# Second cross-attention of a two-layer decoder: contexts, rows of ones and value padding loaded in the stage before, the row of maxima sent ahead of the expert weights, the output bias added later

## The chip, the cores and the metric

One core of a Trainium2 chip. The metric is the device time of one execution in microseconds (us), the median of several. Engines: PE (TensorE: matmuls; PEld is its weight load), DVE (VectorE), ACT (ScalarE), POOL (GpSimd), and SP (SyncE), whose queue issues the transfers. PE reads and writes through SBUF and PSUM; a transfer (DMA) runs on 16 DMA engines of the core.

## The reference, cut to what matters

Sixteen sequences of 100 tokens of width 128 go through two decoder layers, each of them attention, cross-attention to a context of 1444 rows, and a mixture of experts, with a layer norm after every part. The change touches the second layer's linear attention and its cross-attention:

```
# second layer
q, k, v = x Wq + bq, x Wk + bk, x Wv + bv            # 16 heads of 8
q, k = elu(q) + 1, elu(k) + 1
x = norm(x + (q (k^T v) / (q sum(k) + 1e-6)) Wo + bo)

q = x Wq + bq;  k = ctx Wk + bk;  v = ctx Wv + bv    # ctx: [16, 1444, 128], 16 heads of 8
attn = softmax(q k^T / sqrt(8))
x = norm(x + (attn v) Wo^T + bo)
x = norm(x + mixture_of_experts(x))
```

## The kernel before

The kernel is written as a chain of stages. Each stage is one block with a program for each engine; the stages are parted by a barrier of all engines (line 55 in the profile), and inside one each engine runs its instructions in the written order and waits on semaphores. The stages around the change are, in order: the first mixture; a norm (`norm_tokens`, L94 to L124: statistics on DVE, transposes on PE, evacuation to xT on ACT); `linear_attention`; `project_add` (L563 to L576); a second norm; `cross_attention_1`; the second mixture.

`linear_attention` has programs for PE, ACT and DVE alone. SP and POOL go straight to the barrier.

`cross_attention_1` works through the 16 batches, one after the other, with every engine one batch ahead in its preparations. For a batch it needs:

- the context, transposed, 128 x 1444 (`ctxT`, two buffers, 722 KB each), loaded by SP (`load`, L1980);
- the keys: products of the context (L2027) in three thirds, split by ACT (L2136) and DVE (L2232) into a high and a low part, and then copied by SP into a stack of 96 rows (`stack_keys`, twelve transfers, L1988), one for each group of four heads. Row 97 of the stack (`kstack[u][STACK]`) is all ones;
- the queries: products on PE (L2031 four heads at a time, L2034 all), taken by DVE (L2238, L2244), spread over the heads and stacked by POOL (L2184, L2189, L2193). Row 97 of the query stack is the negated maximum of each query's scores, so that one matmul gives the scores less their maximum;
- the maxima: 39 matmuls in a narrow type (L2060), each reduced by DVE (L2275), then a last reduction (L2279), a turn on PE (L2064), a cast on DVE (L2283), and a transfer of 6.5 KB by SP into row 97 (`send_row`, L1994);
- the values (L2039, L2249) in `v`, 121 x 12 x 16 heads x 16 numbers of which 8 are values, the ninth is one (its product is the sum of the softmax) and seven are zero.

These preparations are called units. Before the loop all units of batch 0 are done on their own (`first_plan`); in the loop the units of the next batch lie between the 24 score steps (L2078 scores, L2163 exponentials on ACT, L2091 products with the values) of this one. PE fills three slots of PSUM with units and goes on when DVE has taken the oldest. DVE's part of a step (`take`) is placed by a plan written out by hand (`plan`, `MAXIMA_BY`): the last maximum and the turn fall in step 21 of 24, and there is no unit in steps 22 and 23.

What is done at the start of the block: SP clears 31 semaphores of the mixture, issues the context of batches 0 and 1, waits for the keys of batch 0, issues their twelve copies, then the weights of the second mixture (`ahead`, six transfers, 4.2 MB, L2001), and then the row of maxima of batch 0. PE waits for the first context ahead of everything, though its first two units read only xT. POOL writes the row of ones of the first stack (1 x 5776 numbers, L2204), does the first query stack, and then writes the second row of ones, and the padding of both value buffers (L2209, L2211). DVE scales the query bias (L2300), clears the maxima (L2301), adds the output bias to all of x (L2302), waits for the three, and takes units. PE waits for ones and padding after `first_plan`.

Of the kernel before, what the change touches and what calls it, by code (L numbers as in the profile page):

```python
# [5 lines left out]
ALU = mybir.AluOpType  # L6
ACT = mybir.ActivationFunctionType
F32 = mybir.dt.float32
BF16 = mybir.dt.bfloat16
F32R = mybir.dt.float32r  # L10
# [3 lines left out]
B, L, D = 16, 100, 128  # L14
T = B * L
S = 1444
CH = 12
SP_FULL = S // CH
SP_MAX = SP_FULL + 1
HEADS = 16  # L20
HD0 = 64
HD1 = 8
# [3 lines left out]
STACK = 3 * 4 * HD1  # L26
# [524 lines left out]
def project_add(nc, k, tag, inT, weight, bias_row, x):  # L551

    with Net(nc) as n:
        prod = n.ps(f"{tag}_prod", 4)
        s_prod, s_bias, s_add = k["project_sems"]
        c = k["projects"]
        k["projects"] = c + 1
        block = n.ctx.enter_context(nc.Block())

        @block.tensor  # L560
        def _(pe):
            for b in range(B):
                t = pe.matmul(prod[0:L, b // 4, (b % 4) * D:(b % 4 + 1) * D], inT[:, b * L:(b + 1) * L],  # L563
                              weight, start=True, stop=True)
                if b % 4 == 3:
                    t.then_inc(s_prod, 1)

        @block.vector
        def _(dve):
            dve.tensor_tensor(x[:, :, :], x[:, :, :], bias_row.unsqueeze(1).to_broadcast([L, B, D]),  # L570
                              ALU.add).then_inc(s_bias, 1)
            dve.wait_ge(s_bias, c + 1)
            for g in range(4):
                dve.wait_ge(s_prod, 4 * c + g + 1)
                xg = x[:, 4 * g:4 * g + 4, :].rearrange("l b d -> l (b d)")
                dve.tensor_tensor(xg, xg, prod[0:L, g, :], ALU.add).then_inc(s_add, 1)  # L576
# [1151 lines left out]

def linear_attention(nc, k, x, xT):

    W = D + 1
    WO = D + HEADS
    with Net(nc) as n:
# [21 lines left out]
        s_turn = n.sem("la_s_turn")  # L1757
        s_te = n.sem("la_s_te")
        s_one = n.sem("la_s_one")
        block = n.ctx.enter_context(nc.Block())  # L1760

        @block.tensor
        def _(pe):
# [93 lines left out]

def cross_attention_1(nc, k, ctxT_d, x, xT, bv_rows, ahead):  # L1860

# [5 lines left out]
    NS = 2 * CH  # L1869
# [4 lines left out]
    VW = 16  # L1874
    TILES = -(-HEADS * L // D)
    THIRDS = [(off(0), off(4)), (off(4), off(8)), (off(8), S)]
    with Net(nc) as n:
        ctxT = [n.sb(f"c1_ctxT{u}", [D, S]) for u in range(2)]
        khigh = n.sb("c1_khigh", [D, S], F32R)
        klow = n.sb("c1_klow", [D, S], F32R)  # L1880
        kstack = [n.sb(f"c1_kstack{u}", [D, 4, S], F32R) for u in range(2)]
        k16 = n.sb("c1_k16", [D, S], BF16)
        v = [n.sb(f"c1_v{u}", [SP_MAX, CH, HEADS, VW]) for u in range(2)]
        qT = n.sb("c1_qT", [D, L])
        qbias = n.sb("c1_qbias", [STACK, 4])
        qall = n.sb("c1_qall", [STACK, 4, L])
# [12 lines left out]
        pvb = n.ps("c1_pvb", 1)  # L1899
        aux = n.ps("c1_aux", SLOTS)  # L1900

        s_ctx = [n.sem(f"c1_s_ctx{u}") for u in range(2)]
        s_unit = n.sem("c1_s_unit")
        s_ufree = n.sem("c1_s_ufree")
        s_ahead = n.sem("c1_s_ahead")
# [12 lines left out]
        s_take = n.sem("c1_s_take")  # L1918
        s_fin = n.sem("c1_s_fin")
        s_one = n.sem("c1_s_one")  # L1920
        s_ones = n.sem("c1_s_ones")
        s_pad = n.sem("c1_s_pad")
        s_half = n.sem("c1_s_half")


# [48 lines left out]
        @block.sync  # L1974
        def _(sp):
            for sem in k["mix_sems"].values():
                sp.sem_clear(sem)

            def load(b, u):
                sp.dma_start(ctxT[u][:, :], ctxT_d[bass.ds(b, 1), :, :].rearrange("b d s -> (b d) s"))\  # L1980
                  .then_inc(s_ctx[u], 16)

            def stack_keys(b, u):

                sp.wait_ge(s_ufree, unit(b - 1, LAST_KEYS) + 1)
                for g in range(4):
                    for part, src in enumerate((khigh, khigh, klow)):
                        sp.dma_start(kstack[u][32 * part:32 * part + 32, g, :].bitcast(F32),  # L1988
                                     src[32 * g:32 * g + 32, :].bitcast(F32)).then_inc(s_stack, 16)

            def send_row(b, u):

                sp.wait_ge(s_ufree, unit(b - 1, TURN) + 1)
                sp.dma_start(qstack[u][STACK:STACK + 1, :].bitcast(F32).rearrange("a (t p) -> a t p", t=TILES),  # L1994
                             neg[:, :].bitcast(F32)).then_inc(s_row, 16)

            load(0, 0)
            load(1, 1)
            stack_keys(0, 0)
            for dst, src in ahead:  # L2000
                sp.dma_start(dst, src).then_inc(s_ahead, 16)  # L2001
            send_row(0, 0)
            with sp.Fori(0, (B - 2) // 2) as i:
                for u in range(2):
                    b = 2 * i + u
                    sp.wait_ge(s_unit, unit(b - 1, LAST_KEYS) + 1)
                    load(b + 2, u)
                    stack_keys(b + 1, 1 - u)
                    send_row(b + 1, 1 - u)
            stack_keys(B - 1, 1)  # L2010
            send_row(B - 1, 1)
            sp.wait_ge(s_ahead, 16 * len(ahead))

        @block.tensor
        def _(pe):
# [100 lines left out]
            pe.wait_ge(s_ctx[0], 16)  # L2116
            for i in first_plan:
                do(-1, 0, i)
            pe.wait_ge(s_ones, 4)
            batches(pe, batch)  # L2120
            for s in range(NS - LAG, NS):
                weigh(B - 1, 1, s)
# [54 lines left out]
        @block.gpsimd  # L2177
        def _(pool):
            def stack_queries(b, u):

                pool.wait_ge(s_ufree, unit(b, QT) + 1)
                if not (isinstance(b, int) and b == -1):
                    pool.wait_ge(s_neg, b + 1)
                pool.tensor_tensor(q16[:, :].rearrange("p (h l) -> p h l", h=HEADS), over_heads(k["head_of"][:, :], L),  # L2184
                                   qT[:, :].unsqueeze(1).to_broadcast([D, HEADS, L]), ALU.mult).then_inc(s_q16, 1)
                pool.wait_ge(s_qhigh, b + 2)
                pool.wait_ge(s_q16, b + 2)
                low = slice(32, 64)
                pool.tensor_tensor(qparts[low, :, :], qall[low, :, :], qparts[low, :, :].bitcast(F32),  # L2189
                                   ALU.subtract).then_inc(s_qlow, 1)  # L2190
                pool.wait_ge(s_qlow, b + 2)
                for g in range(4):
                    t = pool.tensor_tensor(  # L2193
                        qstack[u][0:STACK, 4 * g * L:4 * (g + 1) * L].rearrange("p (h l) -> p h l", h=4),
                        over_heads(k["head_in_four"][0:STACK, :], L),
                        qparts[:, g, :].bitcast(F32).unsqueeze(1).to_broadcast([STACK, 4, L]), ALU.mult)
                t.then_inc(s_qstack, 1)

            def batch(b, u, nth, prep=True, tail=True):
                if prep:  # L2200
                    stack_queries(b, 1 - u)

            def set_ones(u):
                pool.memset(kstack[u][STACK:STACK + 1, :, :].bitcast(F32), 1.0).then_inc(s_ones, 1)  # L2204

            def pad_values(u):

                pool.wait_ge(s_ones, u + 2)
                pool.memset(v[u][:, :, :, HD1:VW], 0.0).then_inc(s_pad, 1)  # L2209
                pool.wait_ge(s_pad, u + 1)  # L2210
                pool.memset(v[u][:, :, :, HD1:HD1 + 1], 1.0).then_inc(s_ones, 1)  # L2211

            set_ones(0)
            pool.wait_ge(s_ones, 1)
            stack_queries(-1, 0)
            pool.wait_ge(s_qstack, 1)
            set_ones(1)
            pad_values(0)
            pad_values(1)
            batches(pool, batch)  # L2220

        @block.vector
        def _(dve):
# [67 lines left out]
            def batch(b, u, nth, prep=True, tail=True):  # L2291
                for s in range(NS):
                    if s == LAG and tail:
                        take_half(b - 1, 1)
                    if s == CH + LAG:
                        take_half(b, 0)
                    for i in planned(s, prep, tail):
                        take(b, 1 - u, i)

            dve.tensor_scalar(qbias[:, :], k["bq2_thrice"][:, :], HD1 ** -0.5, None, ALU.mult).then_inc(s_one, 1)  # L2300
            dve.memset(mx[:, :, :], 0.0).then_inc(s_one, 1)  # L2301
            dve.tensor_tensor(x[:, :, :], x[:, :, :], k["bo2_row"][:, :].unsqueeze(1).to_broadcast([L, B, D]),  # L2302
                              ALU.add).then_inc(s_one, 1)
            dve.wait_ge(s_one, 3)
            for i in first_plan:
                take(-1, 0, i)
            batches(dve, batch)
# [9 lines left out]
def decoder(nc, a, out):  # L2317
    with Net(nc) as n:
# [9 lines left out]
        k = {}  # L2328
# [82 lines left out]
        norm_tokens(nc, "n3", k, x, xT)  # L2411
        with Net(nc) as n2:
            tiles, ahead = expert_weights(n2, 1, F1, 4)
            linear_attention(nc, k, x, xT)
            project_add(nc, k, "p4", xT, k["wo1"][:, :], k["bo1_row"][:, :], x)
            norm_tokens(nc, "n4", k, x, xT)
            cross_attention_1(nc, k, a["ctxT"], x, xT, bv_rows[:, :], ahead)
            mixture(nc, "e1", k, x, xT, *tiles, gated=False, out=out)


# [88 lines left out]
```

## Time and profile before

| | us |
|---|---|
| median of 3 runs | 2624.53 |
| lowest, highest | 2621.89, 2625.08 |
| the profiled execution: its time | 2626.1 |
| its span in the trace | 2624.3 |
| PE busy | 2486.0 (95%) |
| DVE busy | 1682.1 (64%) |
| ACT busy | 1341.8 (51%) |
| POOL busy | 954.7 (36%) |

The mean granted clock of PE is 0.951 of full speed. The time of the profiled execution is 1.8 us above its span, and 1.6 us above the median of the runs. Times in the rows count from the start of the span. The stages of interest lie at: linear attention 1726 to 1764, projection and norm to 1782, the cross-attention's start 1782 to 1828, its loop 1828 to about 2424, the second mixture to the end. Issue times of transfers are shown as engine SPq.

### The profile page before, as it was taken

The numbers are of one execution on the slowest core, as the hardware profiler recorded it, in microseconds if no ns is written. First come the engines' busy times: TensorE is split into PE (matmuls) and PEld (weight loads), VectorE is DVE, ScalarE is ACT, GpSimd is POOL, SyncE is SP. The second block draws the span as 40 slices with busy tenths as digits, with TensorE's granted clock in tenths as the row PEclk, the third lists the DMA queues.
The fourth block names the chain that finished last, engine by engine and source line by source line (L and its number), as shares of the span: only waits on it lengthen the run. The fifth ranks groups of instructions, "written<-read, shape, count | busy, mean of one in ns | idle before, by whom it ended". The sixth has DMA issues, their size and how long they took to land. (4 is left out here: it accounts for less than half of the span.)

```text
span 2624.3 us, 43837 instructions
## 1 busy us (share of the span) xinstructions
PE 2486.0 (95%) x13772; PEld 1820.6 (69%) x13772; DVE 1682.1 (64%) x3282; ACT 1341.8 (51%) x2338; POOL 954.7 (36%) x569
## 2 busy tenths in 40 slices
PE   8989999999999999999999988966999999999898
PEld 8857777777777777777777767853555555555676
DVE  5766665666666656656656658876877787784422
ACT  0255454544554455445544536622666666667554
POOL 1035455545545554555455541203122122211111
PEclk6699999999999999999999988976999999999899
DMA  3030000000000000000000000004333332331000
GB/s 99 1 94 24 1 23 24 23 0 23 23 11 13 23 23 0 23 23 23 0 23 12 0 1 1 0 1 133 80 75 73 90 79 62 85 79 35 1 3 9
DMA packets 24811, 86.39 MB, mean 33 GB/s; under 512 B 8233, under 2 KB 10726, under 8 KB 24070
## 3 DMA queue, kind: packets, MB, share of 16 engines
q1 hardware_dynamic: 24250, 84.98, 12.4%
q14 instruction: 93, 0.76, 0.1%
q8 instruction: 36, 0.59, 0.1%
q10 hardware_dynamic: 432, 0.07, 0.0%
HBM read 48.61 MB, written 0.82 MB: 19 GB/s over the span
## 5 line engine op out<-in xcount | busy, mean ns | idle before, releaser
L975 POOL TENSOR_TENSOR acc<-acc,p 120x800 f32<-120x800 f32 (+1 forms) x320 | 607.9, 1900 | 534.5 <-ACT p L913 526.4
L826 PE MATMUL pvb<-p,ctxN 120*128 120x400 f32 (+1 forms) x1536 | 582.3, 501 | 4.2 <-DVE oraw L1065 3.1
L1052 DVE TENSOR_TENSOR p<-ring,krs 120x800 f32<-120x800 f32 (+1 forms) x384 | 378.6, 988 | 265.8 <-PE ring L816 235.3
L892 ACT ACTIVATE sq<-knb 120x512 f32<-120x512 f32 (+1 forms) x368 | 220.0, 598 | 547.1 <-PE knb L748 331.9
L913 ACT ACTIVATE p<-p,bias 120x800 f32<-120x800 f32 (+1 forms) x384 | 366.9, 957 | 152.6 <-DVE p L1052 151.3
L2163 ACT ACTIVATE c_p<-c_ring 120x400 f32<-120x400 f32 (+1 forms) x768 | 338.8, 504 | 190.3 <-PE c_ring L2078 189.5
L826 PEld LDWEIGHTS pvb<-p,ctxN 120*128 120x128 f32 (+1 forms) x1536 | 289.0, 189 | 149.6 <-issue 4.3
L2275 DVE TENSOR_REDUCE c_mx<-c_aux 128x1 f32<-128x480 f32 (+3 forms) x624 | 363.0, 650 | 8.4 <-PE c_aux L2060 6.9
L814 PE MATMUL ring<-qp_high,ctx_high 128*120 128x400 f32 (+1 forms) x768 | 336.7, 438 | 7.8 <-DVE p L1052 7.8
L2078 PE MATMUL c_ring<-c_qstack,c_kstack 97*120 97x400 f32 (+1 forms) x768 | 256.5, 422 | 10.8 <-DMA c_qstack<-c_neg 7.0
L816 PE MATMUL ring<-qp_high,ctx_low 128*120 128x400 f32 (+1 forms) x768 | 264.7, 345 | 0.0
L815 PE MATMUL ring<-qp_low,ctx_high 128*120 128x400 f32 (+1 forms) x768 | 264.3, 344 | 0.0
L987 DVE TENSOR_REDUCE kss<-sq 120x8 f32<-120x512 f32 (+1 forms) x376 | 246.5, 676 | 2.8 <-ACT sq L892 2.6
L2060 PE MATMUL c_aux<-c_k,c_q 128*128 128x480 bf16 (+3 forms) x624 | 217.3, 385 | 6.0 <-DVE c_klow L2232 2.4
L2184 POOL TENSOR_TENSOR c_q<-head_of,c_qT 128x1600 bf16<-128x1600 f32 x16 | 45.9, 2867 | 441.3 <-DVE c_qT L2244 441.3
L1376 POOL TENSOR_TENSOR e_total<-e_total,e_part 128x400 f32<-128x400 f32 x56 | 62.7, 1119 | 339.6 <-DVE e_part L1363 339.5
L746 PE MATMUL knb<-wk_high,ctx_high 128*120 128x512 f32 (+1 forms) x368 | 176.6, 480 | 7.4 <-DMA ctxN<-in_ctxN 5.1
L2078 PEld LDWEIGHTS c_ring<-c_qstack,c_kstack 97*120 97x120 f32 (+1 forms) x768 | 129.2, 186 | 61.8 <-issue 36.6
L2091 PE MATMUL c_pvb<-c_p,c_v 120*32 120x200 f32 (+1 forms) x3072 | 170.4, 339 | 0.1
L814 PEld LDWEIGHTS ring<-qp_high,ctx_high 128*120 128x120 f32 (+1 forms) x768 | 140.1, 182 | 41.6 <-DVE p L1052 12.0
L815 PEld LDWEIGHTS ring<-qp_low,ctx_high 128*120 128x120 f32 (+1 forms) x768 | 140.4, 183 | 29.7 <-issue 27.5
L2060 PEld LDWEIGHTS c_aux<-c_k,c_q 128*128 128x128 bf16 (+1 forms) x624 | 55.9, 98 | 145.9 <-DVE c_mx L2275 100.3
(288 smaller groups left out, 3968.6 us busy)
## 6 DMA issues: line engine op xcount, KB each, us to landing
c_kstack<-c_khigh SPq DMA_DIRECT2D x128, 180.5 KB, 3.8
ctx_in<-in_ctxT SPq DMA_DIRECT2D x16, 722.0 KB, 4.1
c_ctxT<-in_ctxT SPq DMA_DIRECT2D x16, 722.0 KB, 4.1
c_kstack<-c_klow SPq DMA_DIRECT2D x64, 180.5 KB, 3.7
ctxN<-in_ctxN SPq DMA_DIRECT2D x16, 720.0 KB
w_up<-in_w_up SPq DMA_DIRECT2D x2, 2048.0 KB
w_down<-in_w_down SPq DMA_DIRECT2D x1, 2048.0 KB
w_down<-in_w_down SPq DMA_DIRECT2D x1, 1024.0 KB
```

The lines of the kernel that those rows point to most:

```text
L814: pe.matmul(dst, ctx_high[u][:, at], qp_high[u][:, heads], start=True, stop=False)
L815: pe.matmul(dst, ctx_high[u][:, at], qp_low[u][:, heads], start=False, stop=False)
L816: t = pe.matmul(dst, ctx_low[u][:, at], qp_high[u][:, heads], start=False, stop=True)
L826: t = pe.matmul(pvb[:, a, 0:4 * L], ctxN[u][0:rows(c), c, :], p[s % 4][0:rows(c), a * 4 * L:(a + 1) * 4 * L], start=(c == 0), stop=(c == C ...
L913: act.activation(p[s % 4][0:r, :], p[s % 4][0:r, :], ACT.Exp, bias=bias[u][0:r, c:c + 1]).then_inc(s_exp, 1)
L975: pool.tensor_tensor(acc[half][0:r, :], acc[half][0:r, :], p[s % 4][0:r, :], ALU.add).then_inc(s_acc, 1)
L987: dve.tensor_reduce(kss[0:r, s // 2, 8 * (s % 2):8 * (s % 2) + 8], sq[0:r, s % 2, :].rearrange("p (h e) -> p h e", h=8), AX_X, ALU.add).th ...
L1052: dve.tensor_tensor(p[s % 4][0:r, :].rearrange("p (a h l) -> p a h l", a=2, h=4), ring[0:r, 2 * (i % 2):2 * (i % 2) + 2, 0:4 * L].rearrang ...
L2060: t = pe.matmul(aux[0:m, bank, 0:hi - lo], q16[:, t_ * D:t_ * D + m], k16[:, lo:hi], start=True, stop=True)
L2078: t = pe.matmul(ring[0:r, i % RING, 0:4 * L], kstack[u][0:STACK + 1, g, off(c):off(c) + r], qstack[u][:, 4 * g * L:4 * (g + 1) * L], start ...
L2163: act.activation(p[s % 4][0:r, a * 4 * L:(a + 1) * 4 * L], ring[0:r, (2 * s + a) % RING, 0:4 * L], ACT.Exp).then_inc(s_exp, 1)
L2275: dve.tensor_reduce(mx[0:m, t_, part:part + 1], bank[0:m, 0:hi - lo], AX_X, ALU.max).then_inc(s_ufree, counts(b, i))
```

## The change

It touches three things.

1. The buffers `ctxT`, `kstack` and `v` with their semaphores are made in `decoder`, ahead of `linear_attention`, and handed to both stages. `linear_attention` gets programs for SP and POOL. SP loads the contexts of batches 0 and 1, waits for three small memsets of POOL (eight rows of 722 ones; a tile of 121 x 256 zeros; the ninth of each 16 in it set to one), and then copies, for both buffers, the ones into the stack's row 97 and the tile twelve times into the values. The memsets of rows and padding in `cross_attention_1` are gone, and PE (after the first plan, as before) and DVE (ahead of its first take, new) wait for the four transfers.
2. `send_row(0, 0)` stands before the six loads of expert weights and no longer behind them.
3. The addition of the output bias moves from the start of DVE's program to step 22 of batch 0.

```diff
-def linear_attention(nc, k, x, xT):
+def linear_attention(nc, k, x, xT, a, c1):
...
+        s_row_ones = n.sem("la_s_row_ones")
+        row_ones = n.sb("la_row_ones", [8, S // 2], F32R)
+        pad = n.sb("la_pad", [SP_MAX, HEADS, 16])
         block = n.ctx.enter_context(nc.Block())
+
+        @block.sync
+        def _(sp):
+            for u in range(2):
+                sp.dma_start(c1["ctxT"][u][:, :], a["ctxT"][u, :, :]).then_inc(c1["s_ctx"][u], 16)
+            sp.wait_ge(s_row_ones, 3)
+            for u in range(2):
+                sp.dma_start(c1["kstack"][u][STACK:STACK + 1, :, :].bitcast(F32).rearrange("a g s -> a (g s)")
+                             .rearrange("a (p s) -> a p s", p=8), row_ones[:, :].bitcast(F32)).then_inc(c1["s_ones"], 16)
+                sp.dma_start(c1["v"][u][:, :, :, :].rearrange("p c h e -> p c (h e)"),
+                             pad[:, :, :].rearrange("p h e -> p (h e)").unsqueeze(1)
+                             .to_broadcast([SP_MAX, CH, 16 * HEADS])).then_inc(c1["s_ones"], 16)
+
+        @block.gpsimd
+        def _(pool):
+            pool.memset(row_ones[:, :].bitcast(F32), 1.0).then_inc(s_row_ones, 1)
+            pool.memset(pad[:, :, :], 0.0).then_inc(s_row_ones, 1)
+            pool.wait_ge(s_row_ones, 2)
+            pool.memset(pad[:, :, HD1:HD1 + 1], 1.0).then_inc(s_row_ones, 1)
...
-            load(0, 0)
-            load(1, 1)
             stack_keys(0, 0)
+            send_row(0, 0)
             for dst, src in ahead:
                 sp.dma_start(dst, src).then_inc(s_ahead, 16)
-            send_row(0, 0)
...
             pe.wait_ge(s_ctx[0], 16)
             for i in first_plan:
                 do(-1, 0, i)
-            pe.wait_ge(s_ones, 4)
+            pe.wait_ge(s_ones, 16 * 4)
...
-            def set_ones(u):
-                pool.memset(kstack[u][STACK:STACK + 1, :, :].bitcast(F32), 1.0).then_inc(s_ones, 1)
-
-            def pad_values(u):
-
-                pool.wait_ge(s_ones, u + 2)
-                pool.memset(v[u][:, :, :, HD1:VW], 0.0).then_inc(s_pad, 1)
-                pool.wait_ge(s_pad, u + 1)
-                pool.memset(v[u][:, :, :, HD1:HD1 + 1], 1.0).then_inc(s_ones, 1)
-
-            set_ones(0)
-            pool.wait_ge(s_ones, 1)
             stack_queries(-1, 0)
-            pool.wait_ge(s_qstack, 1)
-            set_ones(1)
-            pad_values(0)
-            pad_values(1)
             batches(pool, batch)
...
                     for i in planned(s, prep, tail):
                         take(b, 1 - u, i)
+                    if isinstance(b, int) and b == 0 and s == NS - 2:
+                        dve.tensor_tensor(x[:, :, :], x[:, :, :],
+                                          k["bo2_row"][:, :].unsqueeze(1).to_broadcast([L, B, D]),
+                                          ALU.add).then_inc(s_one, 1)
+                        dve.wait_ge(s_one, 3)
...
             dve.memset(mx[:, :, :], 0.0).then_inc(s_one, 1)
-            dve.tensor_tensor(x[:, :, :], x[:, :, :], k["bo2_row"][:, :].unsqueeze(1).to_broadcast([L, B, D]),
-                              ALU.add).then_inc(s_one, 1)
-            dve.wait_ge(s_one, 3)
+            dve.wait_ge(s_one, 2)
+            dve.wait_ge(s_ones, 16 * 4)
             for i in first_plan:
                 take(-1, 0, i)
```

## Rows read from the trace of the kernel before

**Rows 1.** The page, part 1: busy time, share, instructions.

```profile
PE 2486.0 (95%) x13772; PEld 1820.6 (69%) x13772; DVE 1682.1 (64%) x3282; ACT 1341.8 (51%) x2338; POOL 954.7 (36%) x569
```

**Rows 2.** Busy time by stage: stretch, length, then the engines' busy time.

```profile
core 0: us, PE busy (x) PEld busy (x) DVE busy (x) ACT busy (x) POOL busy (x), PEclk, DMA share, GB/s
1726.40:1781.90 55.50, 36.06 (x168) 29.70 (x168) 42.49 (x145) 10.97 (x16) 0.00 (x0) 0.72 0.00 1
1781.90:1787.80 5.90, 0.00 (x0) 0.00 (x0) 4.89 (x3) 0.00 (x0) 4.91 (x1) 0.50 0.50 174
...
1803.80:1821.90 18.10, 15.48 (x29) 3.04 (x29) 17.51 (x33) 1.22 (x1) 2.79 (x4) 0.57 0.93 261
1821.90:1828.60 6.70, 0.00 (x0) 0.00 (x0) 0.01 (x1) 0.00 (x0) 0.00 (x0) 0.50 0.90 354
...
1867.70:1906.00 38.30, 37.00 (x327) 21.57 (x327) 29.37 (x57) 25.04 (x57) 7.19 (x6) 1.00 0.33 78
```

**Rows 3.** Timeline of the cross-attention's start: start, duration, instruction, idle time before.

```profile
1781.18 0.50 ACT L115 ACTIVATE xT<-n_turned 128x400 f32<-128x400 f32 x1 [0.52 <-PE n_turned L124]
1781.95 4.91 POOL L2204 MEMSET c_kstack<- 1x5776 f32 x1 [67.67 <-POOLq L55]
1781.99 4.89 DVE L2300 TENSOR_SCALAR c_qbias<-bq_thrice 96x4 f32<-96x4 f32 x1 [1.33 <-PEq L55]
...
1787.85 1.65 PE L2031 MATMUL c_aux<-xT,wq_thrice 128*96 128x100 f32 x8 [6.71 <-DMA c_ctxT<-in_ctxT]
...
1789.61 0.57 DVE L2238 SCALAR_TENSOR_TENSOR c_qall<-c_aux,c_qbias 96x400 f32<-96x400 f32 x1 [2.72 <-PE c_aux L2031]
...
1790.56 2.86 POOL L2184 TENSOR_TENSOR c_q<-head_of,c_qT 128x1600 bf16<-128x1600 f32 x1 [3.70 <-DVE c_qT L2244]
```

**Rows 4.** Timeline around the row of maxima: weights, row, first score, next stack.

```profile
1813.43 0.86 SPq L2001 DMA_DIRECT2D w_up<-in_w_up  x1
...
1821.94 0.91 SPq L1994 DMA_DIRECT2D c_qstack<-c_neg  x1
...
1828.64 0.66 PE L2078 MATMUL c_ring<-c_qstack,c_kstack 97*121 97x400 f32 x1 [7.05 <-DMA c_qstack<-c_neg]
...
1847.05 1.40 SPq L1988 DMA_DIRECT2D c_kstack<-c_khigh  x2
```

**Rows 5.** Timeline of the linear attention's start.

```profile
1725.67 0.51 ACT L115 ACTIVATE xT<-n_turned 128x400 f32<-128x400 f32 x1 [0.52 <-PE n_turned L124]
...
1726.48 5.23 PE L1765 MATMUL la_banks<-xT,wq 128*128 128x400 f32 x8 [0.85 <-PEq L55]
```

**Rows 6.** Two stretches of 2 us with the granted clock; columns as in rows 2.

```profile
1730.00:1732.00 2.00, 2.00 (x7) 1.14 (x6) 1.84 (x5) 0.54 (x1) 0.00 (x0) 0.72 0.00 0
...
1792.00:1794.00 2.00, 2.00 (x16) 1.90 (x15) 1.34 (x3) 0.89 (x2) 1.85 (x2) 0.86 0.00 0
```

**Rows 7.** Timeline around the last batch's row of maxima.

```profile
2398.40 0.82 SPq L1994 DMA_DIRECT2D c_qstack<-c_neg  x1
...
2400.45 0.82 PE L2078 MATMUL c_ring<-c_qstack,c_kstack 97*121 97x400 f32 x3
```

**Rows 8.** Transfers, 1804 to 1813.4 (three rows) and 9.5 to 26 (two).

```profile
DMA packets 450, 1.77 MB, mean 188 GB/s; under 512 B 144, under 2 KB 144, under 8 KB 450
...
q1 hardware_dynamic: 450, 1.77, 87.2%
...
c_kstack<-c_klow SPq DMA_DIRECT2D x4, 180.5 KB, 3.8
...
DMA packets 4512, 2.05 MB, mean 124 GB/s; under 512 B 2429, under 2 KB 4388, under 8 KB 4453
...
q1 hardware_dynamic: 4512, 2.05, 53.6%
```

**Rows 9.** Timeline: the bias addition of the projection, and batch 1's first take.

```profile
1764.40 2.29 DVE L570 TENSOR_TENSOR x<-x,bo_row 100x2048 f32<-100x2048 f32 x1 [3.83 <-PEq L55]
...
1869.07 0.57 DVE L2238 SCALAR_TENSOR_TENSOR c_qall<-c_aux,c_qbias 96x400 f32<-96x400 f32 x1 [3.75 <-PE c_aux L2031]
```

More of the change, by code:

```diff
@@ L1853, in _, with cross_attention_1 @@
                 t.then_inc(s_oe, 1)
-def cross_attention_1(nc, k, ctxT_d, x, xT, bv_rows, ahead):
+def cross_attention_1(nc, k, ctxT_d, x, xT, bv_rows, ahead, c1):
     NS = 2 * CH
@@ L1877, in cross_attention_1 @@
     with Net(nc) as n:
-        ctxT = [n.sb(f"c1_ctxT{u}", [D, S]) for u in range(2)]
+        ctxT, kstack, v = c1["ctxT"], c1["kstack"], c1["v"]
         khigh = n.sb("c1_khigh", [D, S], F32R)
         klow = n.sb("c1_klow", [D, S], F32R)
-        kstack = [n.sb(f"c1_kstack{u}", [D, 4, S], F32R) for u in range(2)]
         k16 = n.sb("c1_k16", [D, S], BF16)
-        v = [n.sb(f"c1_v{u}", [SP_MAX, CH, HEADS, VW]) for u in range(2)]
         qT = n.sb("c1_qT", [D, L])
@@ L1900, in cross_attention_1 @@
         aux = n.ps("c1_aux", SLOTS)
-        s_ctx = [n.sem(f"c1_s_ctx{u}") for u in range(2)]
+        s_ctx, s_ones = c1["s_ctx"], c1["s_ones"]
         s_unit = n.sem("c1_s_unit")
@@ L1920, in cross_attention_1 @@
         s_one = n.sem("c1_s_one")
-        s_ones = n.sem("c1_s_ones")
-        s_pad = n.sem("c1_s_pad")
         s_half = n.sem("c1_s_half")
@@ L2413, in decoder @@
             tiles, ahead = expert_weights(n2, 1, F1, 4)
[L2414 to L2417, printed above, removed]
+            with Net(nc) as n3:
+                c1 = {v: [n3.sb(f"c1_{v}{u}", *form) for u in range(2)] for v, form in
+                      (("ctxT", ([D, S],)), ("kstack", ([D, 4, S], F32R)), ("v", ([SP_MAX, CH, HEADS, 16],)))}
+                c1["s_ctx"] = [n3.sem(f"c1_s_ctx{u}") for u in range(2)]
+                c1["s_ones"] = n3.sem("c1_s_ones")
+                linear_attention(nc, k, x, xT, a, c1)
+                project_add(nc, k, "p4", xT, k["wo1"][:, :], k["bo1_row"][:, :], x)
+                norm_tokens(nc, "n4", k, x, xT)
+                cross_attention_1(nc, k, a["ctxT"], x, xT, bv_rows[:, :], ahead, c1)
             mixture(nc, "e1", k, x, xT, *tiles, gated=False, out=out)
```

## The prediction, made before the changed kernel was run

> **What bounds the kernel now.** I read the page's first part, then the busy time by stage, then the timeline of the two stretches in which that table shows TensorE idle, and last the rows on transfers. The page has PE busy for 95% of a span of 2624.3 us [rows 1], so only time in which PE stands still, or is held by something slower, can be won. By stage [rows 2], the second cross-attention's loop runs PE at 37.00 of 38.30 us in a batch. Ahead of that loop the table shows two holes: 1781.90 to 1787.80 (no PE instruction at all, DVE and POOL 4.9 us each, DMA share 0.50) and 1821.90 to 1828.60 (no engine busy, DMA share 0.90). Between them (1803.80 to 1821.90) DVE is busy 17.51 of 18.10 us: the reductions of the first batch's maxima set the pace, not PE.
>
> **First hole.** The last evacuation of the norm starts at 1781.18 and takes 0.50 us, so the block of the cross-attention begins near 1781.7; POOL's first instruction is at 1781.95 and DVE's at 1781.99 [rows 3]. SP first clears its semaphores and only then issues the two context loads. PE's first matmul, a projection of queries, is at 1787.85, and the row names the context's transfer as what ended its wait. These first matmuls read xT and weights, not the context: they wait because the context's wait stands in front of them on PE. On DVE the small qbias operation shows 4.89 us and ends with POOL's memset of 1x5776 (4.91 us). So three things end near 1787: the context, DVE and POOL. The change takes away all three.
>
> **Second hole.** DVE casts the negated maxima, SP issues their row at 1821.94, and PE's first score comes at 1828.64, released by that transfer [rows 4]. Ahead of the row in the same queue stand the six weight loads issued from 1813.43 on (4.2 MB) [rows 4], and the DMA engines are 90% busy through the hole [rows 2].
>
> **The change, part by part.**
> 1) Context loaded early. When does PE start without the wait? The linear attention's block shows it: last evacuation 1725.67 + 0.51 = 1726.18, first matmul 1726.48, 0.30 us later [rows 5]. Applied here: 1781.68 + 0.30 = 1781.98, against 1787.85, a gain of 5.87 us. It holds only if the rest moves along rigidly. DVE needs qbias and a tiny memset of c_mx: done near 1782.2 if no POOL memset lies beside them, while the first take is due only at 1781.98 + 1.65 = 1783.6. POOL waited 3.70 us for qT before its first product [rows 3], so it is driven by DVE and shifts with it. The bound from below: if DVE's stall is its own and stays, the first take comes near 1786.9 and not 1789.61, a gain of 2.7; I take 5.87, as the stall's length and end are those of the POOL memset.
> PE's clock could change the start. Before the linear attention PE ran transposes, then after a gap of under 1 us matmuls from 1726.48, at the lower level (0.50, 1.2 GHz); the mean of 0.72 over 1730 to 1732 puts the rise at about 1731.1. Here, after 6.7 us of idleness, matmuls from 1787.85 and a mean of 0.86 over 1792 to 1794 put it at 1792.6 [rows 6], within 0.1 us the same distance behind the first matmul. So a short gap does not bring the rise nearer: it shifts with the start, worth 0 (0.5 us either way in the range).
> 2) Row ahead of the weights. What does the row take with an idle queue? In the last batch SP issues it at 2398.40 and PE's first score, which waited for it, is at 2400.45: 2.05 us [rows 7]. Against 1828.64 - 1821.94 = 6.70 that is a gain of 4.65. The stack copies ahead of the row take 3.7 to 3.8 us to land [rows 8]; if the row did too, the gain would be 2.9. I take 4.65 (same transfer, same reader) and keep 2.9 for the range. Those copies were issued before 1813.43 and so landed by about 1817, well before the row: they are not late next. The query stack and p's buffers are ready too.
> 3) Weights behind the row. SP issues six loads, then the context of batch 2, then has nothing until the keys of batch 1 are ready, at 1847.05 before [rows 4], 1836.5 after the shift. The loads start near 1817.0 and with that context are 5.0 MB; the hole at a share of 0.90 moved 354 GB/s [rows 2], so 14 us, over near 1831. That is 5.5 us before the next stack copies: cost 0. They now lie beside batch 0 of the loop; if that cover failed, batch 1's first score would be late by what remains, at most the 2.05-us kind of wait plus the overrun. I keep 1 us for it.
> 4) Bias added later. The DVE addition takes 2.29 us where nothing disturbs it [rows 9]. It moves behind the cast of batch 0's row, where DVE is idle for 3.75 us until it takes batch 1's queries at 1869.07 [rows 9]; POOL works only after that take. 2.29 fits: cost 0; without this cover 2.3. Batch 0's own output add comes later on the same engine, so nobody waits for it. The new wait on its semaphore holds only DVE, up to 0.1 us.
> 5) In the linear attention. Added: two context loads, one row of ones per stack, one broadcast of padding per value buffer, all on SP, and three small POOL memsets (722, 256 and 16 elements a partition; at 4.91 us for 5776 that is 0.85 us in all). Both engines stood idle there: POOL busy 0.00, DMA share 0.00 over 55.5 us [rows 2]. The only DVE work that they can meet at the block's start is one small memset of the values' column; then DVE waits for PE's first product, which is issued at 1726.48 and takes over a microsecond at the low clock [rows 5]. Cost 0, at most 0.5.
> 6) Removed from the cross-attention's start: four more memsets and a second row of ones on POOL, behind the query stack. PE reads them only after the maxima: gain 0. PE's and DVE's wait for the four preparing transfers moves to the front, the point of the third rival.
>
> Sum: 5.87 + 4.65 = 10.5 us. The profiled execution took 2626.1 us (span 2624.3), so 2615.6 after; the median of the runs is 1.6 below it, 2624.5, so **2614.0 us**, a ratio of 0.996. The runs of before spread over 3.2 us.
>
> **Rivals.**
> A) The row gains little: the DMA engines take the weights, issued 0.9 us later, beside the row, and it lands with them. For it: in the hole the engines were 90% busy. Against: the weights come behind it in one queue. Only the start is won: 2624.5 - 5.9 = 2618.6.
> B) The start gains little, because DVE or the block's entry holds PE. With DVE's stall kept, 2.7 + 4.65: 2617.2. With nothing won there, 2619.9. Against it: DVE and POOL both begin within 0.3 us of the block's start in this trace, and PE does so in the linear attention. That the change does not do what it says at the start would look the same.
> C) Slower: **the padding lands late.** It is 2 x 121 x 12 pieces of 1 KB, 2.97 MB, begun near 1729.5 behind 1.48 MB of context. The wait for it now stands ahead of DVE's first take, so everything hangs on it. The rate: SBUF to SBUF, 1.77 MB in 9.4 us at 87.2% of 16 engines is 131 engine-us, 13.5 KB a us for one engine; the first loads, 4512 packets of 454 bytes on average, 2.05 MB in 16.5 us at 53.6%, make 14.5 KB a us [rows 8]. Two sizes of packet around 1 KB give nearly one rate, so bytes count and not packets. 2.97 MB is then 220 engine-us: 14 us on 16 engines, landing before 1750. It is due at 1782, from about 1733, 49 us: late with fewer than 4.5 engines, slower than before with fewer than 3.7 (then it passes 1792.5). With 3 engines it would land at 1806, 24 us late: 2614 + 24 = 2638. How many engines take part no row of before shows. By packets instead of bytes (0.29 us each, as the stack copies' mean) it would be 2904 x 0.29 = 842 engine-us, 53 us on 16 engines: 1786, 4 us late, 2618.
> The Trainium skill speaks to this number: in DMA: Bandwidth & Descriptors, section "Why a DMA increments its semaphore by 16 and not by 1", a transfer runs on the largest count up to 16 that divides the slowest dimension on both sides. For 121 partitions that would be 11 engines, so an estimate by that page is 220 / 11 = 20 us, landing near 1753: still in time. A prime number of partitions would by the same rule leave one engine, and the change would lose. No row shown here can test the rule.
>
> **How the numbers follow.** A difference of 0.2%, 5.2 us, is about what a measurement of this kernel can tell from no change; the border is 2619.3. The forecast (2611 to 2617) gets 0.72, rival A 0.09, rival B 0.10 (with C's mild form; mostly between 2617 and 2620), rival C in its slower form 0.07, and 0.02 is left for accidents of either sign. Half of A, with a microsecond on top, and six tenths of B fall within 0.2%. Faster 0.80, same 0.13, slower 0.07. The lower end: 10.5 and 0.5 for the clock, and the 3 us by which runs scatter: 2610.5. The upper end takes in A, the bound 2.9 for the row, and B at 2619.9 with the 1 us kept for the weights: 2621.
>
> **What would show it.** Right: PE's first projection within 0.4 us of the block's start; qbias at 0.1 us; the interval from the row's issue to the first score near 2.1 us; weights moving beside batch 0 and that batch still about 39 us; the bias addition at 2.3 us in a DVE gap; padding landed long before the linear attention ends. Wrong: a wait of DVE for the padding's transfers, a stall of PE at the row as long as before, an addition that delays the take of batch 1's queries, or a linear attention that is longer than 55.5 us from its first matmul to the next cross-attention's start.

## The result, and the profile after

| | before | after |
|---|---|---|
| median of 6 runs, us | 2625.88 | 2615.14 |
| lowest, highest | 2621.89, 2630.13 | 2612.28, 2617.22 |
| profiled execution, span | 2624.3 | 2613.2 |

The ratio is 0.9953, with a 95% interval of 0.9936 to 0.9970: faster by about 11 us. The forecast was 2614.0 us, 10.5 us less than before. That it meets the median to 1.1 us is in part luck, since runs of one kernel scatter by 5 to 8 us here; what the traces say of each term is told below. Twelve later runs gave a ratio of 0.9962 (0.9948 to 0.9976).

The page of the kernel after, the counterpart of [rows 1]. PE does the same work; three POOL instructions are gone:

```profile
span 2613.2 us, 43837 instructions
PE 2485.9 (95%) x13772; PEld 1821.1 (70%) x13772; DVE 1679.7 (64%) x3282; ACT 1340.9 (51%) x2338; POOL 941.5 (36%) x566
```

The cross-attention's start after, the counterpart of [rows 3]; columns are start, duration, engine, line, instruction, and the idle time before with its releaser:

```profile
1780.28 0.50 ACT L115 ACTIVATE xT<-n_turned 128x400 f32<-128x400 f32 x1 [0.52 <-PE n_turned L124]
...
1781.09 1.62 PE L2047 MATMUL c_aux<-xT,wq_thrice 128*96 128x100 f32 x8 [0.85 <-PEq L55]
1781.09 0.17 DVE L2305 TENSOR_SCALAR c_qbias<-bq_thrice 96x4 f32<-96x4 f32 x1 [1.33 <-PEq L55]
1781.21 0.09 DVE L2306 MEMSET c_mx<- 128x39 f32 x1
...
1782.85 0.57 DVE L2238 SCALAR_TENSOR_TENSOR c_qall<-c_aux,c_qbias 96x400 f32<-96x400 f32 x1 [1.55 <-PE c_aux L2047]
```

PE starts 0.31 us behind the last evacuation (forecast 0.30), qbias takes 0.17 us instead of 4.89, and the first take waits for nothing but PE. The row of maxima, as [rows 4]:

```profile
1815.16 0.84 SPq L2012 DMA_DIRECT2D c_qstack<-c_neg  x1
1816.04 0.51 SPq L2018 DMA_DIRECT2D w_up<-in_w_up  x1
...
1817.37 0.99 PE L2094 MATMUL c_ring<-c_qstack,c_kstack 97*121 97x400 f32 x2 [2.56 <-DMA c_qstack<-c_neg]
```

The added instructions of SP and POOL in the linear attention, in the timeline:

```profile
1725.79 0.85 SPq L1768 DMA_DIRECT2D c_ctxT<-in_ctxT  x2
1725.79 0.69 POOL L1779 MEMSET la_row_ones<- 8x722 f32 x1 [12.16 <-POOLq L55]
...
1727.77 0.96 SPq L1773 DMA_DIRECT2D c_v<-la_pad  x1
1728.77 5.65 SPq L1771 DMA_DIRECT2D c_kstack<-la_row_ones  x1
1734.46 2.13 SPq L1773 DMA_DIRECT2D c_v<-la_pad  x1
```

And a stretch of the padding that they move, columns as in [rows 2] (granted clock, DMA share and GB/s are the last three):

```profile
1734.00:1745.00 11.00, 4.62 (x22) 3.42 (x21) 9.70 (x18) 1.91 (x1) 0.00 (x0) 0.80 0.77 151
```

The issue of the second row of ones, behind the first padding, shows 5.65 us, where the first one shows 0.78. That was not in the forecast; here nobody waits for it.

The padding has landed near 1751, 31 us ahead of the first take at 1782.85. The weights, issued from 1816.04 on, move beside batch 0 and are down by 1832:

```profile
1745.00:1751.00 6.00, 6.00 (x31) 6.00 (x30) 4.47 (x24) 0.00 (x0) 0.00 (x0) 0.51 0.76 155
1751.00:1754.00 3.00, 3.00 (x27) 3.00 (x26) 2.83 (x15) 0.00 (x0) 0.00 (x0) 1.00 0.08 21
...
1830.00:1832.00 2.00, 1.75 (x12) 0.96 (x8) 1.49 (x4) 0.90 (x2) 0.00 (x0) 1.00 0.24 96
1832.00:1836.00 4.00, 4.00 (x40) 2.18 (x42) 2.97 (x6) 2.50 (x6) 0.00 (x0) 1.00 0.00 1
```

PE's first matmul of the projection behind the linear attention, before and then after:

```profile
1764.40 5.79 PE L563 MATMUL p_prod<-wo,xT 128*100 128x128 f32 x32 [0.85 <-PEq L55]
```

```profile
1763.98 5.62 PE L563 MATMUL p_prod<-wo,xT 128*100 128x128 f32 x32 [1.15 <-PEq L55]
```

The idle time at this barrier is 0.85 us in the four profiles without the padding in the linear attention (`before`, `row_only` and the two `ctx_only` runs below) and 1.15 us in the eight with it. So the added work costs 0.3 us there; whether SP's or POOL's part does it is open.

**One table for all runs.** A profile shifts as a whole by what happens earlier: the linear attention's first matmul lies between 1725.83 and 1738.96 in the twelve profiles listed. So I take distances, each a difference of two starts in the timeline. A: from the linear attention's first matmul to the cross-attention's first. B: on to the issue of batch 0's row. C: on to the first score. D: on to the issue of batch 1's row. Sum: from the linear attention's first matmul to the issue of batch 2's row, which adds one undisturbed batch (38.0 to 38.1 in all).

```
                     A      B      C      D     sum   sum - before
before             61.37  34.09  6.70  36.70  176.96
after              55.26  34.07  2.21  36.83  166.43   -10.5
after_again        55.49  34.05  2.23  36.84  166.69   -10.3
row_only           61.03  34.12  2.29  37.19  172.74    -4.2
early_only         55.25  34.07  8.11  37.27  172.78    -4.2
ctx_only           55.38  36.33  6.60  36.84  173.17    -3.8
ctx_only_add_late  55.53  36.30  7.02  36.66  173.55    -3.4
add_at_start       55.67  34.06  2.22  36.87  166.88   -10.1
add_mid            55.68  34.06  2.23  39.17  169.22    -7.7
fill               55.47  34.05  2.07  35.95  165.61   -11.4
pad_112            55.66  34.06  2.23  36.84  166.83   -10.1
pad_116            55.49  34.06  2.22  36.86  166.69   -10.3
```

The two profiles of the changed kernel differ by 0.26 us in the sum; I don't read less than about 0.4 us from it.

**The clock behind D.** PE stands still ahead of batch 0's first score, and starts at a granted clock of 0.50 (1.2 GHz); it is at 1.00 (2.4 GHz) a few us later. How much later differs. Here is the stretch from 4.5 to 6.5 us behind the first score, in `before`, `after`, `row_only` and `early_only` (granted clock is the third number from the end):

```profile
1833.14:1835.14 2.00, 2.00 (x16) 1.97 (x16) 1.19 (x2) 1.63 (x4) 1.61 (x1) 0.90 0.00 0
```

```profile
1821.87:1823.87 2.00, 2.00 (x15) 1.97 (x15) 1.14 (x2) 1.53 (x4) 1.61 (x1) 0.84 1.05 426
```

```profile
1836.21:1838.21 2.00, 2.00 (x12) 1.98 (x12) 0.77 (x2) 1.48 (x3) 1.61 (x1) 0.65 1.01 409
```

```profile
1828.26:1830.26 2.00, 2.00 (x11) 1.98 (x11) 0.72 (x1) 1.48 (x3) 1.61 (x1) 0.61 0.00 0
```

The means put the rise at 4.9, 5.1, 5.9 and 6.1 us behind the first score, and D is 36.70, 36.83, 37.19 and 37.27: half a microsecond for each microsecond that the rise is late. So D's differences among these four are the clock's; what sets the moment of the rise is not shown.

### The profile page after: what moved, and what is told of

Its sections match the earlier page's. It is cut to its first block and busy times, and to the rows that moved or that the text cites. A ratio compares the mean times of both kernels' runs of the same rounds, so it can differ in the third digit from the quotient of the medians.

```text
span 2613.2 us, 43837 instructions
## 1 busy us (share of the span) xinstructions
PE 2485.9 (95%) x13772; PEld 1821.1 (70%) x13772; DVE 1679.7 (64%) x3282; ACT 1340.9 (51%) x2338; POOL 941.5 (36%) x566
```

## The experiments

**Each part alone.**

```diff
 # row_only: the kernel before
             stack_keys(0, 0)
+            send_row(0, 0)
             for dst, src in ahead:
                 sp.dma_start(dst, src).then_inc(s_ahead, 16)
-            send_row(0, 0)
```

> The kernel before with one edit: the row of maxima of batch 0 goes ahead of the six weight loads. Theory: the two gains are independent, so this gives the row's alone: from the row's issue to the first score 2.1 to 2.3 us instead of 6.70, 4.5 us in all, ratio 0.998. The start stays as before: first matmul 5.9 us behind its place, first take at the old distance. Rival: the weights beside the row slow it, and the gap stays above 4 us; the gain is then under 2.5 us.

Ratio 0.9977 (0.9966 to 0.9988). C fell by 4.4 us to 2.29 us, as in the changed kernel, and A stayed within its scatter. The sum gained 4.2 and not 4.5, as D grew by 0.5 us with the later rise of the clock. The weights issued right behind the row don't slow it:

```profile
1829.42 0.90 SPq L1994 DMA_DIRECT2D c_qstack<-c_neg  x1
...
1831.71 1.00 PE L2078 MATMUL c_ring<-c_qstack,c_kstack 97*121 97x400 f32 x2 [2.63 <-DMA c_qstack<-c_neg]
```

`early_only` is the changed kernel with these two lines exchanged back.

> The changed kernel with the row back behind the weights. Theory: gain of the start alone, 6.1 us against before (distance from the linear attention's first matmul to the cross-attention's first matmul 55.3 us instead of 61.4), and the row's gap is 6 to 7 us again; ratio 0.9977. Rival: with everything 6 us earlier the weights, too, start earlier and the row waits as long or longer, so that the gap grows and part of the gain is lost: gain under 4 us.

Ratio 0.9979 (0.9969 to 0.9990). A fell by 6.1 us as the theory said, but C grew from 6.70 to 8.11, where 6 to 7 us had been expected, D grew by 0.6 us with the clock's later rise, and the sum gained 4.2 and not 6.1, near the rival's bound of 4. So the two parts alone add up to 8.4 us in the sum, and together they gave 10.5. The row's landing is tied to the weights: from the issue of w_up to the first score it is 15.2 us before, 16.4 here, 15.2 and 15.5 in the two runs below. The weights were issued as far behind PE's start as before (25.8 and 25.6 us), so they did not start earlier against the row; one profile can't say whether the 1.2 us belong to the change or to the transfers' scatter.

**What held the start.** `ctx_only` is the kernel before with the context loads moved, `ctx_only_add_late` has the bias addition at step 22 as well:

```diff
 # linear_attention, both
+        @block.sync
+        def _(sp):
+            for u in range(2):
+                sp.dma_start(c1["ctxT"][u][:, :], a["ctxT"][u, :, :]).then_inc(c1["s_ctx"][u], 16)
 # cross_attention_1, both
-            load(0, 0)
-            load(1, 1)
```

> The kernel before with the two context loads moved into the linear attention and nothing else: POOL's memsets of ones and padding and the addition of the bias stay at the cross-attention's start, the row stays behind the weights. Theory: the first hole has three causes that end together, so taking one away gives little: PE starts near 0.3 us behind the block's start, but DVE's qbias still shows 4.9 us beside POOL's memset of 4.9, the first take comes no earlier than 4.9 us into the block, and the gain is between 0.5 us (bias addition really runs behind the stall, 2.3 us) and 2.7 us (it runs within it). Rival: only the wait for the context held the start, and the gain is 5.9 us.

> As the run with only the contexts moved, but the bias addition too stands at step 22 of batch 0. POOL's memsets stay at the start, the row behind the weights. Theory: DVE's qbias is held by POOL's memset for 4.9 us, then takes at once: the gain is 2.7 us, whichever place the addition took before; against the run with only the contexts moved this tells how long the addition ran on the path, 0 or 2.3 us. Rival: DVE's stall belonged to the addition and not to the memset; then qbias shows 0.1 us and the gain is the full 5.9 us.

Ratios 0.9988 (0.9977 to 1.0000) and 0.9984 (0.9969 to 0.9998). The first, and then the second:

```profile
1785.24 4.91 POOL L2204 MEMSET c_kstack<- 1x5776 f32 x1 [67.54 <-POOLq L55]
1785.28 1.62 PE L2031 MATMUL c_aux<-xT,wq_thrice 128*96 128x100 f32 x8 [0.85 <-PEq L55]
1785.28 4.89 DVE L2300 TENSOR_SCALAR c_qbias<-bq_thrice 96x4 f32<-96x4 f32 x1 [1.33 <-PEq L55]
1785.41 4.77 DVE L2302 TENSOR_TENSOR x<-x,bo_row 100x2048 f32<-100x2048 f32 x1
...
1790.26 0.57 DVE L2238 SCALAR_TENSOR_TENSOR c_qall<-c_aux,c_qbias 96x400 f32<-96x400 f32 x1
```

```profile
1788.93 4.91 POOL L2204 MEMSET c_kstack<- 1x5776 f32 x1 [67.69 <-POOLq L55]
1788.97 4.89 DVE L2305 TENSOR_SCALAR c_qbias<-bq_thrice 96x4 f32<-96x4 f32 x1 [1.33 <-PEq L55]
1793.77 0.09 DVE L2306 MEMSET c_mx<- 128x39 f32 x1
1793.92 0.57 DVE L2238 SCALAR_TENSOR_TENSOR c_qall<-c_aux,c_qbias 96x400 f32<-96x400 f32 x1
```

PE starts at once, and DVE stands as long as POOL's memset runs. The take comes 5.0 us behind PE's start (1.76 in the changed kernel). With or without the addition qbias shows 4.89 us, so the stall is the memset's. The addition in turn costs nothing beside it: the take waits for it, and yet comes 4.98 us behind PE's start with it and 4.95 without it, so it was done by the end of the stall. Against before, the take is 2.7 us nearer to the linear attention's first matmul (1790.26 - 1729.90 = 60.4, before 63.1). The sum gained more, 3.8 and 3.4, where 0.5 to 2.7 had been expected: PE did its second and third unit during the stall, and of the 3.2 us by which the take is late only 2.3 remain at the row (B 36.3 against 34.07). The rest of the 5.9 us came only once the memset was gone too.

**The place of the bias addition.**

```diff
 # add_mid: the changed kernel
-                    if isinstance(b, int) and b == 0 and s == NS - 2:
+                    if isinstance(b, int) and b == 0 and s == 9:
```

`add_at_start` puts the addition and its wait back between the memset of c_mx and the first take.

> The changed kernel with the addition of the output bias back at the start of DVE's program. Theory: nothing covers it there any more, since the POOL memset and the context are gone. DVE is ready 0.26 + 2.3 us into the block, the first take, now 1.76 us behind PE's first matmul, comes at 2.5 us, and all that follows shifts by 0.8 us: distance from PE's first matmul to the row's issue 34.9 instead of 34.07. Rival: the take waits for the whole addition and PE's clock falls back, so that more than 2 us are lost.

> The changed kernel with the addition of the output bias at step 9 of batch 0, amid the reductions of the maxima, instead of step 22. Theory: its cover at step 22 is DVE's idle time before batch 1's queries (3.75 us before, 3.84 now with the addition in it); at step 9 DVE has little slack, PE's units wait for their slot, and batch 0 from its first score to batch 1's is longer by 1 to 2.3 us than the 39.1 of before. Rival: PE's scores and value products go on beside it, the units catch up by step 21, and batch 0 is as long as before: cost 0 at either place.

Ratios 0.9963 (0.9949 to 0.9978) and 0.9970 (0.9960 to 0.9981). First the low part of the keys in the changed kernel, then the start of `add_at_start`:

```profile
1785.62 0.72 DVE L2232 SCALAR_TENSOR_TENSOR c_klow<-c_aux,bk,c_khigh 128x484 fp32r<-128x484 f32 x1 [1.97 <-ACT c_khigh L2152]
```

```profile
1789.10 1.62 PE L2047 MATMUL c_aux<-xT,wq_thrice 128*96 128x100 f32 x8 [0.85 <-PEq L55]
...
1789.23 2.24 DVE L2302 TENSOR_TENSOR x<-x,bo_row 100x2048 f32<-100x2048 f32 x1
...
1791.51 0.57 DVE L2238 SCALAR_TENSOR_TENSOR c_qall<-c_aux,c_qbias 96x400 f32<-96x400 f32 x1
...
1793.63 0.72 DVE L2232 SCALAR_TENSOR_TENSOR c_klow<-c_aux,bk,c_khigh 128x484 fp32r<-128x484 f32 x1 [1.32 <-ACT c_khigh L2152]
```

The take is 0.65 us late (2.41 us behind PE's start), but DVE's next deadline is the low part of the keys, for which it waits on ACT anyway: 1.97 us in the changed kernel, 1.32 here. So 0.65 is absorbed, B is 34.06, and my 0.8 us was wrong. At step 9 the addition costs its full length: D is 39.17 against 36.84, 2.3 us. At step 22 it costs nothing (D 36.83; before 36.70). The row of the changed kernel, as [rows 9], has 1.57 us of idle time left behind it:

```profile
1854.10 2.27 DVE L2300 TENSOR_TENSOR x<-x,bo_row 100x2048 f32<-100x2048 f32 x1
1857.94 0.57 DVE L2238 SCALAR_TENSOR_TENSOR c_qall<-c_aux,c_qbias 96x400 f32<-96x400 f32 x1 [1.57 <-PE c_aux L2047]
```

**Filling the wait for the row.**

```diff
 # fill: the changed kernel, PE's program
                     first = max(1 if units and units[0] in KEYS else 0, len(units) - 2)
+                    if isinstance(b, int) and b == 0 and s == 0:
+                        first = len(units)
```

> The changed kernel with one edit on TensorE: in batch 0's first step both units of batch 1's queries (L2047, L2050) go ahead of the first score instead of behind it. They need nothing of the row, so they fill the 2.56 us in which PE now waits for it; they take 1.9 us from the first to the last at the low clock. Theory: the row's latency is pure idle time of PE, so the loop ends 1.9 us earlier, about 2 us against the changed kernel, 12.5 against before, ratio 0.9952. Rival: batch 0 is held by the exponentials or by DVE and not by PE, and the gain is under 0.5 us.

Ratio 0.9959 (0.9944 to 0.9974): not told apart from the changed kernel by time. The sum is 0.8 to 1.1 us shorter, half of the 1.9 us expected. Two stretches of 8 us, first of `after_again` (score at 1821.25), then of `fill` (score at 1821.33):

```profile
1825.00:1833.00 8.00, 7.95 (x56) 5.83 (x54) 4.59 (x7) 5.99 (x14) 6.15 (x6) 0.91 0.99 397
```

```profile
1825.00:1833.00 8.00, 7.95 (x68) 5.93 (x66) 5.02 (x8) 5.87 (x14) 4.32 (x5) 0.89 0.94 386
```

The means of 0.91 and 0.89 put the clock's rise at 1826.4 and 1826.8; stretches of 0.5 us narrow this to 1826.46 and 1826.69. Counted from each trace's first matmul of the linear attention these are the same moment, 96.98 and 96.95 us, although `fill` has PE working 2 us earlier. So the 1.9 us of units done in the wait make room, ahead of the rise, for as much other work at 1.2 GHz, and that work would have taken about half as long at 2.4 GHz (the two key products L2043 take 1.87 us ahead of the rise and 1.00 at 1861.85 in `after_again`): 0.95 us. That fits the number; it was not tested otherwise.

**The padding's engines.** Each padding transfer is cut in two by partitions, at 112, 116 or 113:

```diff
+                for lo, hi in ((0, 113), (113, SP_MAX)):
+                    sp.dma_start(c1["v"][u][lo:hi, :, :, :].rearrange("p c h e -> p c (h e)"),
+                                 pad[lo:hi, :, :].rearrange("p h e -> p (h e)").unsqueeze(1)
+                                 .to_broadcast([hi - lo, CH, 16 * HEADS])).then_inc(c1["s_ones"], 16)
```

> The changed kernel with each padding transfer of 121 partitions cut in two, of 112 and 9 partitions. In the changed kernel's trace the padding moves at 151 to 155 GB/s with a DMA share of 0.77 and ends 25.5 us behind the linear attention's first matmul. Theory: the number of engines is the largest number up to 16 that divides the partitions (11 of 121; the Trainium skill's DMA: Bandwidth & Descriptors has this rule), about 13.9 KB a us for each. With 112 all 16 take part, share near 1.0 and about 220 GB/s, and the padding ends about 6 us earlier, at 19.6. The kernel's time does not change, as nobody waits. Rival: the share of 0.77 is the cost of pieces of 1 KB on all 16 engines, and rate and end stay as they are.

> The same with 116 and 5 partitions. Theory: 116 lets only 4 engines take part (4 x 29): 2.85 MB at 4 x 13.9 KB a us are 51 us, and with contexts and remainders the padding lands about 59 us behind the linear attention's first matmul, while DVE's first take is due at 57.0: 2 us late, of which about 1 is absorbed before the row of maxima. About 1 us slower than the changed kernel, still faster than before. Rival (engine number does not depend on the partitions): landing at 26 us or sooner, no change.

> The same with 113 and 8 partitions; 113 is prime. This is the forecast's slower rival, made on purpose. Theory: one engine, 2.78 MB at 13.9 KB a us are 200 us, landing 206 us behind the linear attention's first matmul instead of the 57 at which the first take is due: 149 us late, about 2763 us in all. SP should also be seen blocked in issuing the later transfers, so that part of the delay shows at the linear attention's barrier. Rival (engine number does not depend on the partitions): no change against the changed kernel.

`pad_112` took 2615.8 us in its single run. `pad_116`: ratio 0.9956 (0.9939 to 0.9973). `pad_113`: 2696.0 us, ratio 1.0256 (1.0239 to 1.0273). Stretches of `pad_112`, `pad_116` and `pad_113`:

```profile
1733.50:1749.50 16.00, 9.62 (x41) 7.11 (x40) 13.79 (x27) 3.52 (x4) 0.00 (x0) 0.82 1.05 223
```

```profile
1737.20:1768.20 31.00, 18.77 (x103) 17.00 (x102) 23.40 (x79) 3.93 (x5) 0.00 (x0) 0.72 0.28 87
```

```profile
1736.30:1784.30 48.00, 18.26 (x101) 16.41 (x99) 22.79 (x78) 3.92 (x5) 0.00 (x0) 0.65 0.07 24
1784.30:1844.50 60.20, 0.00 (x0) 0.00 (x0) 0.00 (x0) 0.00 (x0) 0.00 (x0) 0.50 0.08 26
```

The shares are 1.05, 0.28 and 0.07, with 0.77 in the changed kernel: each a little above 16, 4, 1 and 11 sixteenths (1.00, 0.25, 0.06, 0.69). By the rule of the Trainium skill (DMA: Bandwidth & Descriptors, "Why a DMA increments its semaphore by 16 and not by 1") 112, 116, 113 and 121 partitions give 16, 4, 1 and 11 engines; the traces agree. Divided by these counts, the rate of one engine is no constant: 151 / 11 = 14 GB/s in the changed kernel and 223 / 16 = 14 with all engines, but 87 / 4 = 22 and 24 alone. So `pad_116` landed about 40 us behind the linear attention's first matmul, not 59, and cost nothing. But SP's last issue in it runs from 1747.83 to 1764.79, and the projection starts at 1767.49: there was little room left.

`pad_113` lost 80 us against the changed kernel, not 149, and all of it at the barrier, where only a part had been expected. SP's issues, and PE's first matmul of the projection behind the linear attention:

```profile
1730.26 56.23 SPq L1774 DMA_DIRECT2D c_v<-la_pad  x2
1786.53 0.67 SPq L1771 DMA_DIRECT2D c_kstack<-la_row_ones  x1
1787.25 57.47 SPq L1774 DMA_DIRECT2D c_v<-la_pad  x2
...
1845.81 5.44 PE L563 MATMUL p_prod<-wo,xT 128*100 128x128 f32 x32 [80.21 <-PEq L55]
```

Of the first pair, the transfer of 8 partitions behind that of 113 takes 55.42 us to issue. That reads as a queue without room until most of the padding ahead has moved; no run looks into the queue itself. SP's last issue ends at 1844.72, and PE stands at the stage's barrier for 80.2 us. The padding is down before the take comes (transfers end in the stretch 1844 to 1850, the take is at 1864.51), and the take's wait costs nothing.

## Why the prediction came out as it did, point by point

1. **Context early:** 5.87 us forecast. From the last evacuation's end to PE's first matmul it was 6.17 us and is 0.31: 5.86 found. B did not move (34.07 against 34.09). A fell by 6.11, a little more; point 5 has the rest. Removing the context's wait alone is worth 3.4 to 3.8 us in the sum; the bound of 2.7 fits the take itself, but left out what PE does meanwhile. **The step on the clock failed:** the rise was to keep its distance behind the first matmul, 4.7 us. In the changed kernel the mean of 0.61 below puts it at 1784.95, 3.9 us behind the first matmul at 1781.09 (3.9 in `after_again` too). It came 0.8 us nearer; as B stayed all the same, it was worth nothing. So the 0 of the forecast held, but not its reason.
2. **Row ahead:** 4.65 forecast from the last batch's row, 4.49 found (6.70 to 2.21); the bound of 2.9 was not needed.
3. **Weights behind the row:** 0 forecast, with the weights over near 1831; they were down by 1832. The next stack copies were issued 110.07 us behind the linear attention's first matmul (before 120.57), as the forecast had it. D is 36.83 against 36.70, and that is the clock's rise, as shown above.
4. **Bias later:** 0 forecast, 0 found, and 2.3 without cover, as `add_mid` shows. That it also costs nothing at the start was not seen: by the trace the edit is worth nothing by itself in the changed kernel.
5. **Linear attention:** 0 forecast, at most 0.5. From its first matmul to the projection's it is 37.92 us before and 38.15 after, with 0.3 us more at its barrier. This was made up for by the stretch from there to the norm's last evacuation, 16.78 before and 16.30 after; the clock rose 4.3 us behind the projection's first matmul before and 3.9 after. 5.86 - 0.23 + 0.48 are A's 6.11. The POOL memsets took 1.1 us and not 0.85. The steps missed SP's blocked issue of 5.65 us.
6. **Sum:** 10.5 forecast, 10.5 and 10.3 in the two profiles, 10.7 between the medians. That it meets so closely is luck in the last tenths: the two large terms were right to 0.2 us, and what was put at 0 moved by some tenths either way.

The stretch for point 1, after (before: [rows 6]), and for point 2 the weight load of the last batch's score before, which names what it waited for:

```profile
1781.83:1785.83 4.00, 4.00 (x20) 3.05 (x19) 1.01 (x3) 1.50 (x3) 2.10 (x1) 0.61 0.00 0
```

```profile
2400.45 0.48 PEld L2078 LDWEIGHTS c_ring<-c_qstack,c_kstack 97*121 97x121 f32 x3 [0.32 <-DMA c_qstack<-c_neg]
```

Rival A is refuted by `row_only`. Rival B's condition, a stall of DVE's own, is refuted: the stall went with the memset. **Rival C failed in its mechanism and its price.** It took 13.5 KB a us for each engine, whatever their number, and let the wait of DVE decide, with a border at 4.5 engines. In its place the runs showed 22 to 24 KB a us where few engines run, a landing with 4 engines some 17 us ahead of the take, and a loss that comes through SP's long issues and the barrier. The loss with one engine is real, 80 us.

## What to carry to other kernels

A hole that three causes end together pays only when the last of them goes: lay the ends side by side (here a transfer, a memset on POOL, an operation of DVE held by it) before pricing any one. A small transfer that a stage waits for goes ahead of bulk loads in its queue; price it by the same transfer elsewhere in the trace with an idle queue. When transfers move into an earlier stage, count not only when they land but how long they hold the issuing engine, because a barrier waits for that engine; and look at the number of partitions, since 113 and 8 instead of 121 of them cost 80 us.

## What the runs showed of the hardware that was not expected

- The issue of a transfer can itself take long behind a bulk one: 0.8 us free, 5.65 us behind 1452 pieces of 1 KB on 11 engines, 55.42 us behind 1356 pieces on one.
- One DMA engine alone moved pieces of 1 KB from SBUF to SBUF at 24 GB/s, each of 4 at 22, each of 11 or 16 together at 14.
- A DVE operation of 0.17 us on 96x4 elements stood for 4.89 us beside a POOL memset of 4.91 us, in each of the four profiles with the memset at the start.
- PE's clock rose at the same moment with and without 2 us of matmuls in the wait ahead of it (`fill`), and filling that wait at the low clock returned half of the work moved.
- A batch that starts at the low clock got 0.5 us longer for each microsecond by which the rise came later (4.9 to 6.1 us behind its first score).
